# Expert rows added into the output by a chained scatter DMA, without a combining stage

**Trace summary.** One profiled execution on the slowest core, in us unless ns is written; L12 is line 12 of the kernel. 1 busy time (PEld: TensorE's weight loads), 2 busy tenths in 40 slices (PEclk: granted clock), 3 DMA queues, 4 the chain that ended last, 5 costly groups with the idle time before them and its releaser, 6 DMA issues. The chain is left out here.

```text
span 342.2 us, 6686 instructions
## 1 busy us (share of the span) xinstructions
PE 237.9 (70%) x1761; PEld 192.1 (56%) x1762; DVE 210.2 (61%) x594; ACT 138.4 (40%) x290; POOL 116.9 (34%) x119
## 2 busy tenths in 40 slices
PE   0043677999998988899687430199898989899200
PEld 0033355777675756566455320099897979898100
DVE  7972254488879797989876747035454545454036
ACT  1020633666654645464434300244453535454034
POOL 9450000002062432516062456454343434344300
PEclk9999986999998999999999855569999999999955
DMA  6790234040504223140400001242121212110067
GB/s 196 219 294 23 61 69 122 10 114 19 126 32 106 50 72 84 39 115 31 123 33 7 26 25 37 49 86 69 48 65 47 62 54 55 54 23 12 11 174 195
DMA packets 33292, 25.97 MB, mean 76 GB/s; under 512 B 4557, under 2 KB 30288, under 8 KB 33264
## 3 DMA queue, kind: packets, MB, share of 16 engines
q1 hardware_dynamic: 30672, 20.83, 24.0%
q0 software_dynamic: 2592, 4.81, 4.4%
HBM read 11.38 MB, written 6.38 MB: 52 GB/s over the span
## 5 line engine op out<-in xcount | busy, mean ns | idle before, releaser
L1178 POOL DMA_INDIRECT places<-yrow,desti x40 | 38.8, 970 | 54.6 <-DVE yrow L1236 51.6
L470 POOL TENSOR_TENSOR rstd<-var,halves 128x2 f32<-128x2 f32 x8 | 5.7, 712 | 127.4 <-DVE var L726 127.4
L655 DVE TENSOR_REDUCE mraw<-s_ps 128x8 f32<-128x1024 f32 x32 | 39.0, 1220 | 15.1 <-PE s_ps L887 14.9
L1229 DVE TENSOR_TENSOR acts<-silu,s_ps 128x352 f32<-128x352 f32 x40 | 20.9, 521 | 37.3 <-ACT silu L1200 37.3
L1287 PE MATMUL k_ps<-wd_sb,actsT 128*128 x240 | 34.6, 280 | 5.7 <-ACT actsT L1206 3.3
L479 POOL DMA_INDIRECT lists<-hrec,rowi x32 | 34.6, 1081 | 11.0 <-issue 8.8
L537 ACT ACTIVATE pt<-s_ps 128x1024 f32<-128x1024 f32 x32 | 32.4, 1013 | 13.3 <-PE s_ps L918 13.3
L1287 PEld LDWEIGHTS k_ps<-wd_sb,actsT 128*128 128x128 f32 x240 | 29.9, 191 | 8.2 <-issue 8.0
L1200 ACT ACTIVATE silu<-s_ps 128x352 f32<-128x352 f32 x40 | 18.5, 463 | 30.9 <-PE s_ps L1263 30.9
L915 PE MATMUL s_ps<-arena_r 128*128 128x512 f32 x64 | 29.3, 458 | 1.5 <-ACT pt L537 1.2
L918 PEld LDWEIGHTS s_ps<-mT,sel 128*128 128x128 f32 x128 | 25.2, 197 | 3.2
(11 more groups left out here) (153 smaller groups left out, 509.9 us busy)
## 6 DMA issues: line engine op xcount, KB each, us to landing
arena_r<-arena_r SPq DMA_DIRECT2D x32, 128.0 KB, 2.4
rec<-lists SPq DMA_DIRECT2D x40, 64.5 KB, 1.9
arena_r<-k_new SPq DMA_DIRECT2D x32, 64.0 KB, 2.0
arena_r<-k_new SPq DMA_DIRECT2D x8, 256.0 KB, 2.4
w_lo<-in_wgate SPq DMA_DIRECT2D x1, 1408.0 KB, 8.7
w_lo<-in_wup SPq DMA_DIRECT2D x1, 1408.0 KB, 12.6
wd_sb<-in_wdown SPq DMA_DIRECT2D x2, 512.0 KB, 12.7
x_sb<-places SPq DMA_DIRECT2D x4, 256.0 KB, 4.5
```

Source lines behind the costliest of these rows:

```text
L655: dve.tensor_reduce(mraw[:, kt, :, j * G:(j + 1) * G], s1_ps[:, :, :].rearrange("p a (g k) -> p a g k", g=G), AX.X, ALU.max).then_inc(T["m ...
L1178: pool.indirect_dma_start(places, bass.IndirectOffsetOnAxis(ap=desti[:, u:u + 1], axis=0), yrow[:, u, :], None, bounds_check=TOPK * NTOK - ...
L1229: dve.tensor_tensor(acts[:, v % 2, 0:F], silu[:, v % 2, :], s_ps[:, 2 * (v % 2) + 1, 0:F], ALU.mult).then_inc(E["acts"], 1)
```

**Old kernel.**

- median of 3 runs: 345.04 us (341.97 to 345.63)
- span of the profiled execution (the page states no other time for it): 342.2 us
- attention, about 25 to 230 us: PE / DVE / ACT / POOL busy: 151.2 / 137.7 / 87.1 / 61.6 us
- experts, 230 to 322 us: PE / DVE / ACT / POOL busy: 82.7 / 42.9 / 41.5 / 38.8 us
- combining, 322 to 343 us: PE / DVE / ACT / POOL busy: 0.0 / 8.0 / 6.6 / 0.0 us

**Computes.**

```python
x = x + tanh(g_xattn) * cross_attention(layernorm(x), ctx, mask)
h = layernorm(x)
scores = h @ router_w                               # 8 experts
routing_weights, routing_idx = top_k(softmax(scores), 2)
routing_weights /= sum(routing_weights)
# expert e: (silu(h @ gate[e]) * (h @ up[e])) @ down[e],  F = 352
x = x + tanh(g_ffn) * sum_over_2(routing_weights * expert(h))
```

**Change tried.** The rows after attention are stored to `out` by SyncE while attention goes on. The routing weights are computed batch by batch in the attention stage and travel in a second extra column of a list row. In the expert stage VectorE scales a result row as it copies it from PSUM, and the scatter adds it to its row of `out`; as both experts of a row add to the same place, each scatter waits until the one before it has landed. `places` and the last stage are gone. Blank rows get a place out of bounds, as before.

```diff
-REC = D + 1
+REC = D + 2
-NOWHERE = 2 * TOPK * NTOK
+NOWHERE = 2 * NTOK
...
# attention, SyncE
+                def keep_rows(at):
+                    n = at[0]
+                    sp.wait_ge(T["x2"], (n + 1) * QT)
+                    settle(sp)
+                    sp.dma_start(out[bass.ds(n * SQ, SQ), :].rearrange("(t p) d -> p t d", p=P),
+                                 xn[:, bass.ds(n * QT, QT), :]).then_inc(x2_out, 16)
...
                 def iteration(on, first):
                     on(2, load)
+                    on(-1, keep_rows)
                     on(2, k_groups, 0)
...
# attention, ScalarE (last of its iteration)
+                def soft(at):
+                    n = at[0]
+                    act.wait_ge(T["r_gap"], n + 1)
+                    wait(act, T["r_g2"], n)
+                    act.activation(ed[:, :], gap[:, bass.ds(n * QT, QT)], ACT.Exp).then_inc(T["r_ed"], 1)
...
# attention, VectorE (between divide and ranks)
+                def weights(at):
+                    n, i, u = at
+                    dve.wait_ge(T["r_ed"], n + 1)
+                    wait(dve, T["r_w1"], n)
+                    dve.tensor_scalar(e1[:, :], ed[:, :], 1.0, None, ALU.add).then_inc(T["r_e1"], 1)
+                    dve.wait_ge(T["r_e1"], n + 1)
+                    wait(dve, T["r_g1"], n)
+                    dve.reciprocal(w1[:, :], e1[:, :]).then_inc(T["r_w1"], 1)
+                    dve.wait_ge(T["r_w1"], n + 1)
+                    dve.wait_ge(T["r_hd"], n + 1)
+                    first = hrec[:, u, :, 0, D + 1:REC].rearrange("p t c -> p (t c)")
+                    dve.tensor_scalar(first, w1[:, :], tg[:, 1:2], None, ALU.mult).then_inc(T["r_g1"], 1)
+                    dve.wait_ge(T["r_g1"], n + 1)
+                    dve.tensor_tensor(hrec[:, u, :, 1, D + 1:REC].rearrange("p t c -> p (t c)"), first, ed[:, :],
+                                      ALU.mult).then_inc(T["r_g2"], 1)
...
# experts, GpSimd
                 def step(s, i, u):
                     pool.wait_ge(E["y"], s + 1)
                     pool.wait_ge(E["di"], s + 1)
+                    if at := tile_at(s, i, u, 1):
+                        _, r, v = at
+                        pool.wait_ge(sent[v], (r + 1) * 16)
                     settle(pool)
-                    pool.indirect_dma_start(places, bass.IndirectOffsetOnAxis(ap=desti[:, u:u + 1], axis=0),
-                                            yrow[:, u, :], None, bounds_check=TOPK * NTOK - 1,
-                                            oob_is_err=False).then_inc(sent[u], 16)
+                    pool.indirect_dma_start(out, bass.IndirectOffsetOnAxis(ap=desti[:, u:u + 1], axis=0),
+                                            yrow[:, u, :], None, bounds_check=NTOK - 1, oob_is_err=False,
+                                            compute_op=ALU.add).then_inc(sent[u], 16)
...
# experts, VectorE
-                        dve.tensor_copy(yrow[:, v, :], y_ps[:, 0:D]).then_inc(E["y"], 1)
+                        dve.tensor_scalar(yrow[:, v, :], y_ps[:, 0:D], rec[:, v, D + 1:REC], None,
+                                          ALU.mult).then_inc(E["y"], 1)
...
# the combining stage: loads of places, weights, scaling, sums, stores
-        C = sems("c_", "ed e1 w1 w2 wg1 wg2 s wy sum out")
...
```

More of the change, by code:

```diff
@@ L78, in build @@
         lists = nc.dram_tensor("lists", (BLANK + P, REC), F32).ap()
-        places = nc.dram_tensor("places", (TOPK * NTOK, D), F32).ap()
         x_sb = sb("x_sb", [P, TT, D])
@@ L187, in build @@
         rowi = att("rowi", [P, 2, QT, TOPK], U32)
+        ed = att("ed", [P, QT])
+        e1 = att("e1", [P, QT])
+        w1 = att("w1", [P, QT])
         s_ps = pb("s_ps", [P, 4, 512])
@@ L247, in _ @@
                           allow_small_or_imprecise_dtypes=True).then_inc(S["base"], 1)
-                pool.iota(dest[:, :, :], pattern=[[P, QT], [NTOK, TOPK]], base=0, channel_multiplier=1,
+                pool.iota(dest[:, :, :], pattern=[[P, QT], [0, TOPK]], base=0, channel_multiplier=1,
                           allow_small_or_imprecise_dtypes=True).then_inc(S["base"], 1)
@@ L340, in build @@
                  "mT_ps mT s2 ex pv rden ot oT y x2 r_st r_mv r_var r_rs r_h r_hd r_dest r_hT_ps r_hT r_lg_ps "
-                 "r_lg r_top r_ti r_tf r_hot r_sel r_gap r_rk_ps r_pos r_prod r_row r_cnt r_rowi w_hi w_lo")
+                 "r_lg r_ed r_e1 r_w1 r_g1 r_g2 r_top r_ti r_tf r_hot r_sel r_gap r_rk_ps r_pos r_prod r_row r_cnt r_rowi w_hi w_lo")
         r_sent = [sem(f"b_sent{u}") for u in range(2)]
+        x2_out = sem("b_x2_out")
         ctx_s = [sem(f"b_ctx{u}") for u in range(2)]
@@ L454, in general @@
                     q_groups(at)
+                    keep_rows(at)
                 def iteration(on, first):
                     on(2, load)
+                    on(-1, keep_rows)
                     on(2, k_groups, 0)
@@ L464, in sync_ @@
                     sp.wait_ge(r_sent[u], B // depth * QT * TOPK * 16)
+                sp.wait_ge(x2_out, B * 16)
             def gpsimd_(pool):
@@ L475, in send @@
                     pool.wait_ge(T["r_hd"], n + 1)
+                    pool.wait_ge(T["r_g2"], n + 1)
                     settle(pool)
@@ L567, in general @@
                     hT_out(at)
+                    soft(at)
                 def iteration(on, first):
@@ L583, in iteration @@
                     on(0, w_high)
+                    on(-1, soft)
                 drive(act, general, iteration)
@@ L737, in records @@
                     wait(dve, T["r_dest"], n)
-                    dve.tensor_copy(hrec[:, u, :, :, D:REC], dest[:, :, :].unsqueeze(3)).then_inc(T["r_hd"], 1)
+                    dve.tensor_copy(hrec[:, u, :, :, D:D + 1], dest[:, :, :].unsqueeze(3)).then_inc(T["r_hd"], 1)
                     dve.wait_ge(T["r_hd"], n + 1)
@@ L815, in general @@
                     sent_before(at)
-                    for part_ in (deviations, records, logits_out, choices, ranks):
+                    for part_ in (deviations, records, logits_out, choices, weights, ranks):
                         part_(at)
@@ L839, in iteration @@
                     on(0, divide)
+                    on(-1, weights)
                     on(-1, ranks)
@@ L1234, in step @@
                         dve.wait_ge(E["y_ps"], n + 1)
-                        dve.tensor_copy(desti[:, v:v + 1], rec[:, v, D:REC]).then_inc(E["di"], 1)
-                        dve.tensor_copy(yrow[:, v, :], y_ps[:, 0:D]).then_inc(E["y"], 1)
+                        dve.tensor_copy(desti[:, v:v + 1], rec[:, v, D:D + 1]).then_inc(E["di"], 1)
+                        dve.tensor_scalar(yrow[:, v, :], y_ps[:, 0:D], rec[:, v, D + 1:REC], None,
+                                          ALU.mult).then_inc(E["y"], 1)
                 steps(dve, step, 3)
```

**Predicted.** The prediction took the expert stage to be bound by a chain of 40 scatters, each waiting for the previous landing: 230.7 (first scatter's start) + 39 x 4.0 (links) + 3 (landing and close) = 390 us, range 346 to 430 us.

**Outcome.** New time over old: 1.185, so slower.

The changed kernel takes 406.44 us (median of 4 runs, 405.24 to 407.40), the kernel before 343.88 us beside it: a ratio of 1.185, 95% interval 1.180 to 1.190. The profiled execution took 405.24 us, its span is 403.5 us.

The account below looks back on a forecast made before the run.

Parts of the forecast that it names:

- The chain bounds the expert stage: Expert stage: 40 scatters, each issued after the previous landing, are slower than a tile's work; eight buffers only delay the queueing.
- A link of 4.0 us, the likeliest between 3.1 and 4.05 us and more: Expert stage: time between scatter starts, 4.0 us likeliest; 3.1 us would give 355 us in total, 5 us 429 us.
- the two ways of counting: Scatter landing: its 2.2 us count either from the start of GpSimd's instruction or from its end, 0.97 us later.
- The floor of 3.1 us: Scatter chain: 0.88 us release plus 2.2 us landing counted from the instruction's start, before any cost of adding; 355 us in total.
- the count that did not apply, 4.05 us: Scatter chain: landing counted from the instruction's end, 0.88 + 0.97 + 2.2 us a link, before any cost of adding.
- The fastest way out: Scatter chain: landing counts from the start, release takes 0.30 us, link 2.5 us, total 331 us; faster by over 1%: 0.08.
- Reading and adding in memory as the addition's price: Scatter landing: adding must read the rows in memory first, which costs something on top of either link; no size given.
- Of the 21.8 us behind the last scatter, 3 us of landing and close stay and 19 us go with the combining stage: End of kernel, 320.4 to 342.2 us: removing the combining stage saves about 19 us, all on the path; some 3 us stay.
- Attention takes 0 to 5 us more: Attention stage: eight stores and the weights, four small VectorE instructions and one Exp per batch, have slack; 0 to 5 us.

**Why the prediction was right, and which terms missed.**

The changed kernel takes 406.4 us and the one before 343.9; 390 us in a range of 346 to 430 were predicted. The main cause of the outcome is the wait for the scatter before. It turns 40 scatters that overlapped with the tiles into a chain of round trips, 4.14 us each, where a tile needs 2.3 us.

- *The chain bounds the expert stage*: right. The table gives the kernel with the wait and the addition taken away separately (without the wait each result goes to a row of its own, and attention stores its rows three times); the wait costs 41.6 us with plain scatters and 73.5 us with adding ones. The addition costs 1.1 us without the wait, which the spread of the runs does not tell from nothing, and 33.1 us with it. So the addition is expensive only because each one is waited for. In the changed kernel 38 of the 40 scatters started on the landing of the one before.

| | scatters not waiting for each other | each waits for the one before |
|---|---|---|
| plain scatters | 331.80 us, one every 2.31 us | 373.37 us, one every 3.34 us |
| adding scatters | 332.94 us, one every 2.32 us | 406.44 us, one every 4.14 us |

- *A link of 4.0 us, the likeliest between 3.1 and 4.05 us and more*: nearly right (4.14 us), but the two ways of counting were not told apart. The landing counts from the start of GpSimd's instruction: in the chain of waits of the changed kernel a link is 0.84 to 0.96 us from a landing to the next start, and some 3.2 us to the next landing, with nothing between. The floor of 3.1 us was therefore the one that applied, with 3.34 us measured without the addition, and the addition made up the rest: 0.81 us a link, 31.5 us over 39 links. It was said to cost something and given no number. GpSimd's instruction grew from 0.97 to 1.54 us by it; for tiles of blank rows alone a link grew by about 0.6 us (from 2.93 to 3.07 us to 3.56 to 3.65 us), so most of the price is there without a row being added. That 4.0 us came so near is in part luck: it is about the value of the count that did not apply, 4.05 us, with nothing for the addition. The fastest way out, a start 0.30 us after the landing and a link of 2.5 us, did not come about, as the start came 0.84 to 0.96 us after the landing.

- *Reading and adding in memory as the addition's price*: not shown as the main part. The 0.57 us by which the instruction grew is the size of the growth for blank rows, and most of the 0.81 us. The adding scatter also comes as 144 packets in the profile, the plain one as 32, with rows to add or without. What part of the 0.81 us is the packets and what the reading was not tried.

- *Of the 21.8 us behind the last scatter, 3 us of landing and close stay and 19 us go with the combining stage*: mis-sized. From the last scatter's start to the end are 7.8 us after. In the kernel before, 6.7 us already lay between the last scatter (320.38 us) and the first load of the combining stage (327.11 us), and about as much stays after the change. The stage itself was worth 14.8 us: 346.64 us with the attention part of the change alone, 331.80 us with neither addition, wait nor combining stage.

- *Attention takes 0 to 5 us more*: right in size, though it does not have the slack that was claimed: the attention part alone makes the kernel 1.3% slower (0.7 to 1.9%), and the first scatter starts 3.4 us later in the changed kernel.

The sum of 390 us therefore lacked 3.4 us ahead of the chain, 5.5 us in its links (39 x 4.14 = 161.5, not 156) and 4.8 us behind it: 403.7 us, the span of 403.5 us. The measured 406.4 us is a median of times, which lie some 2 us above the spans. By times the account is 341.4 us (the kernel before, beside the experiments) + 5.2 (attention) - 14.8 (no combining stage) + 41.6 (wait) + 33.1 (addition under the wait) = 406.5 us; the steps add up by construction, and the last one compares runs of two sittings, in which the kernel before took 343.9 and 341.4 us, so it is good to some 2 us.

A fixed cost of such transfers is also what the Trainium skill states, in "DMA: Bandwidth & Descriptors", section "Anatomy of one DMA — SWDGE (gpsimd) path": a fixed part of about 2 us, dominated by the confirmation that the data has landed. The traces agree on the amount, with median landings of 2.2 us for the plain scatter and 2.4 us for the one in a chain, and about 2.1 us for tiles that moved nothing; what part of it is confirmation no run here shows. The same page of the Trainium skill, "Rules for kernel authors", says why the wait cannot just be dropped: an accumulating DMA reads its destination and writes it later, and another write that lands in between is lost. No run here tried that; the run without the wait gave each result a row of its own.

**What to carry to other kernels.**

Forty adding scatters that overlapped with the work cost 1.1 us more than plain ones; the same scatters, made to wait for the one before, cost a full round trip each time, 4.14 us on average and 3.6 us even where nothing was moved. So multiply the round trip, from landing to landing, by the number of links before a stage is traded for a chain: 14.8 us of combining were saved for 74.7 us of waiting and adding. Count a landing from the start of its issue, and do not book what lies between the last transfer of a stage and the next stage's first instruction as saved when the next stage goes: here it was 6.7 us before, and 7.8 us to the end after.

**What the runs showed of the hardware.**

- An adding indirect scatter of 128 rows of 512 bytes occupies GpSimd for 1.54 us, a plain one for 0.97 us, and lands 3.2 us after its start, against 2.2 us (2.4 us in the chain). It comes as 144 packets where the plain one has 32, also when all its rows are out of bounds and it moves nothing.
- From a landing to the start of the next scatter on GpSimd pass 0.84 to 0.96 us in the changed kernel; in one link read piece by piece, 0.51 us of 0.87 us are one stretch of issuing.
- From the start of the stage's last scatter to the next stage's first load or to the end of the span pass 6.6 to 7.8 us in the six kernels, in which nothing that the profile counts as busy runs after the scatter itself.
- TensorE's granted clock was 1.00 (2.4 GHz) while tiles followed each other every 2.3 us, and also every 3.34 us. Where they were 4.14 us apart it was 0.93 in the mean: at 250 to 255 us it was still 1.00, with TensorE busy for 3.8 of the 5 us; at 255 to 260 us it was 0.72, with 3.5 us busy, at 260 to 265 us 0.60 (most of the time at 1.2 GHz), with 4.9 us busy, and from 265 to 275 us 1.00 again. The same matmuls took 81.9, 91.8 and 100.6 us.
